# Five engines' loops in a four-stage language-model kernel, written out as straight-line programs

## The chip, the cores and the metric

The kernel runs on one core of one Trainium2 chip. The metric is the device time of one execution in microseconds (us); lower is better. The core has five engines that run their own instruction streams and meet through semaphores: TensorE (PE; its weight loads are shown as PEld), VectorE (DVE), ScalarE (ACT), GpSimd (POOL) and SyncE (SP), which here issues nearly all transfers.

## The reference, cut to what matters

8192 tokens (4 batches of 2048) are embedded, go through a latent attention with 16 heads and a rotary part, then through a mixture of 32 experts with one expert per token.

```python
h = take(weight, token_ids)                       # 4 x 2048 x 256
x = layernorm(h)
ct_q, ct_kv = x @ Wd_q + b, x @ Wd_kv + b
query = heads(ct_q @ Wu_q + b) + heads(rope(ct_q @ Wq_r + b))
key   = heads(ct_kv @ Wu_k + b) + heads(rope(x @ Wk_r + b))
value = heads(ct_kv @ Wu_v + b)
h = h + softmax(query @ key.T / scale) @ value @ Wo + b
xt = layernorm(h)
probs = softmax(xt @ w_router); top1 = argmax(probs)
slot = top1 * C + pos                             # pos: place among the expert's tokens, at most C = 320
y = (silu(buf @ w_gate) * (buf @ w_up)) @ w_down  # per expert, buf holds its tokens
h = h + xt + where(accepted, y[slot] * gate, 0)
```

## The kernel before

The program has four stages, one after the other, each a block in which every engine has its own hand-written stream. What is to be done next on an engine is fixed by that stream alone; the engines meet by semaphore waits that count upwards through a stage.

- **Stage A** (`phase_a`, up to about 294 us of the trace): 16 chunks of 512 tokens, four per batch. Gather, norm, projections, rotary terms. ACT's `split` (L363) writes one part of queries and one of keys per chunk.
- **Stage B** (`phase_b`, to about 3074 us): attention. 16 groups of four heads, two groups to a *step*, so 8 steps. A step has 8 *units* (one group, 512 queries), a unit 64 *tiles* (128 keys of one head, 512 queries). Per tile PE makes the scores (L745) in one of three PSUM banks, ACT takes their exponential (L843), PE weighs the values (L762). About one and a third units ahead, PE makes the same scores once more (L714) and DVE reduces them to row maxima (L858, 32 reductions of 128x1024 per unit). Early in every unit ACT copies the finished sum of the unit before out of PSUM (L823), so that the starts of L823 mark the units.
- **Stage C** (`phase_c`, to about 3326 us): output projection, second norm, router and token slots, 16 chunks again. DVE's `compare` (L1252) runs once per chunk.
- **Stage D** (`phase_d`, to the end): 16 pairs of experts, four pairs to a step. Per pair PE does gate and up (L1489, in two halves, with the transposes L1478 of the next pair between them) and down (L1499, 5 blocks of 128 token slots).

In all four stages each of the five streams is a loop over batches (A, C) or steps (B, D), with the last one written out behind it, since it has less to do. In B the first step is written out too. So A and C run three of their four batches in the loop, D three of its four steps, and B six of its eight (steps 1 to 6, between the written-out steps 0 and 7). Python unrolls what stands inside such a loop: the loop body of one step of B has 512 tiles.
The loops are `with eng.Fori(first, end) as step`. In C and D one helper, `loops(eng, ...)`, writes them for all five engines. For example, on PE in stage B:

```python
                step_of(0, True, False)
                with pe.Fori(1, STEPS - 1) as step:
                    step_of(step, False, False)
                step_of(STEPS - 1, False, True)
```

Of the kernel before, what the change touches and what calls it, by code (L numbers as in the profile page):

```python
# [16 lines left out]
BATCH, SEQ, DM = 4, 2048, 256  # L17
# [43 lines left out]
def phase_a(nc, dram, out):  # L61

    with ExitStack() as ctx:
# [81 lines left out]
        with nc.Block() as block:  # L145
            @block.sync
            def _(sp):
# [49 lines left out]
            def _(pool):  # L197
# [51 lines left out]
                with pool.Fori(0, BATCH - 1) as b:  # L249
                    for k in range(CPB):  # L250
                        chunk(b, k, False)
# [4 lines left out]
            def _(pe):  # L256
# [69 lines left out]
                with pe.Fori(0, BATCH - 1) as b:  # L326
                    for k in range(CPB):
                        chunk(b, k, False)
# [4 lines left out]
            def _(act):  # L333
# [43 lines left out]
                with act.Fori(0, BATCH - 1) as b:  # L377
                    for k in range(CPB):
                        chunk(b, k, False)
# [4 lines left out]
            def _(dve):  # L384
# [60 lines left out]
                with dve.Fori(0, BATCH - 1) as b:  # L445
                    for k in range(CPB):
                        chunk(b, k, False)
# [4 lines left out]
def phase_b(nc, dram, out):  # L452
# [11 lines left out]
    STEPS = QUADS // 2  # L464
# [31 lines left out]
    with ExitStack() as ctx:  # L496
# [63 lines left out]
        with nc.Block() as block:  # L560
            @block.sync
            def _(sp):
# [86 lines left out]
                with sp.Fori(1, STEPS - 1) as step:  # L649
                    step_of(step, False, False)  # L650
# [6 lines left out]
            def _(pool):  # L657
# [31 lines left out]
                with pool.Fori(1, STEPS - 1) as step:  # L689
                    step_of(step, False, False)  # L690
# [4 lines left out]
            def _(pe):  # L695
# [108 lines left out]
                with pe.Fori(1, STEPS - 1) as step:  # L804
                    step_of(step, False, False)
# [6 lines left out]
            def _(act):  # L812
# [33 lines left out]
                with act.Fori(1, STEPS - 1) as step:  # L846
                    step_of(step, False, False)
# [4 lines left out]
            def _(dve):  # L852
# [36 lines left out]
                with dve.Fori(1, STEPS - 1) as step:  # L889
                    step_of(step, False, False)  # L890
# [28 lines left out]
def phase_c(nc, dram, out, experts):  # L919
# [4 lines left out]
    with ExitStack() as ctx:  # L924
# [110 lines left out]
        with nc.Block() as block:  # L1035
            @block.sync
            def _(sp):
# [52 lines left out]
                loops(sp, chunk)  # L1090
# [5 lines left out]
            def _(pool):  # L1096
# [39 lines left out]
                loops(pool, chunk)  # L1136

            @block.tensor
            def _(pe):
# [54 lines left out]
                loops(pe, chunk)  # L1194

            @block.scalar
            def _(act):
# [11 lines left out]
                loops(act, chunk)  # L1209

            @block.vector
            def _(dve):
# [123 lines left out]
                loops(dve, chunk)  # L1336

def phase_d(nc, dram, out, experts):
# [9 lines left out]
    with ExitStack() as ctx:  # L1349
# [47 lines left out]
        def loops(eng, pair):  # L1397
            with eng.Fori(0, STEPS - 1) as s:
# [5 lines left out]
        with nc.Block() as block:  # L1404
            @block.sync
            def _(sp):
# [17 lines left out]
                loops(sp, pair)  # L1424
# [4 lines left out]
            def _(pool):  # L1429
# [36 lines left out]
                loops(pool, pair)  # L1466

            @block.tensor
            def _(pe):
# [47 lines left out]
                loops(pe, pair)  # L1517

            @block.scalar
            def _(act):  # L1520
# [20 lines left out]
                loops(act, pair)  # L1541

            @block.vector
            def _(dve):
# [24 lines left out]
                loops(dve, pair)  # L1569
# [76 lines left out]
```

## Time and profile before

| what | value |
|---|---|
| median of the 3 timed runs | 3721.45 us (3713.33 to 3727.41) |
| the profiled execution's own time | 3699.95 us |
| its span, first to last instruction | 3698.2 us |
| PE / DVE / ACT / POOL busy | 91% / 80% / 66% / 18% of the span |
| mean granted TensorE clock | 0.937 of full speed (2.4 GHz) |
| instructions recorded | 81405 |
| stage A / B / C / D | about 294 / 2780 / 251 / 372 us |

How to read it: a row of the profile gives an engine, a line of the kernel, the tiles written and read, how often and how long.
### The profile page before, as it was taken

What the parts mean: (1) busy time and instruction counts of PE and PEld (TensorE: products, weight loads), DVE (VectorE), ACT (ScalarE), POOL (GpSimd) and SP (SyncE); (2) the same over time, 40 slices, a digit from 0 to 9 for tenths busy, and PEclk for the clock granted to TensorE, in tenths of its full rate; (3) what the DMA queues carried; (4) which work ended last, traced back from release to release, by engine and by line L of the source; (5) the groups of instructions that cost most, each with busy time, mean ns of one, the idle gap of its engine ahead of it and who ended that gap; (6) DMA issues with size and microseconds to landing.
All of it is one profiled execution on the core that took longest, in us unless ns stands there. A gap on an engine that the chain in (4) does not pass through costs nothing. (4 is left out here: it accounts for less than half of the span.)

```text
span 3698.2 us, 81405 instructions
## 1 busy us (share of the span) xinstructions
PE 3364.0 (91%) x27520; PEld 1443.8 (39%) x27520; DVE 2950.7 (80%) x3192; ACT 2445.8 (66%) x4516; POOL 656.3 (18%) x871
## 2 busy tenths in 40 slices
PE   7994999999999999999999999999999995756778
PEld 3441333333333333333333333333333334644555
DVE  5776899999989989997999899999999954762122
ACT  3430888888878878886888788888888881001111
POOL 7870000000000000000000000000000002554454
PEclk9995999999999999997999899999999997767889
DMA  6884202121111202020211111120202004673342
GB/s 209 257 253 93 53 16 63 24 50 36 43 36 38 59 15 59 20 59 14 60 35 39 36 42 37 39 59 14 65 16 58 14 19 133 179 226 114 122 132 67
DMA packets 239227, 268.32 MB, mean 73 GB/s; under 512 B 50587, under 2 KB 170948, under 8 KB 235496
## 3 DMA queue, kind: packets, MB, share of 16 engines
q1 hardware_dynamic: 223488, 233.77, 23.4%
q0 software_dynamic: 15360, 29.50, 2.7%
q8 instruction: 238, 3.90, 0.5%
q14 instruction: 141, 1.16, 0.1%
HBM read 159.56 MB, written 111.88 MB: 73 GB/s over the span
## 5 line engine op out<-in xcount | busy, mean ns | idle before, releaser
L858 DVE TENSOR_REDUCE max_parts<-ps_m 128x2 f32<-128x1024 f32 x2048 | 2490.1, 1224 | 204.2 <-PE ps_m L714 191.3
L843 ACT ACTIVATE probs<-ps_s 128x512 f32<-128x512 f32 x4096 | 2215.5, 596 | 344.8 <-PE ps_s L745 276.0
L745 PE MATMUL ps_s<-queries,keys 51*128 51x512 f32 x4096 | 1529.8, 457 | 59.8 <-ACT probs L843 36.8
L714 PE MATMUL ps_m<-keys,queries 48*128 48x512 f32 x4096 | 1528.8, 459 | 43.9 <-DMA queries<-halves_q 29.6
L762 PE MATMUL ps_o<-probs,vals 128*32 128x256 f32 x16384 | 1330.3, 397 | 0.0
L745 PEld LDWEIGHTS ps_s<-queries,keys 51*128 51x128 f32 x4096 | 621.0, 188 | 924.9 <-issue 853.9
L714 PEld LDWEIGHTS ps_m<-keys,queries 48*128 48x128 f32 x4096 | 611.6, 190 | 95.9 <-DVE max_parts L858 52.8
L762 PEld LDWEIGHTS ps_o<-probs,vals 128*32 128x32 f32 x16384 | 324.9, 108 | 751.3 <-issue 749.8
L678 POOL TENSOR_TENSOR heads_out<-weighted,recip_rows 128x512 f32<-128x512 f32 x64 | 82.2, 1284 | 2308.2 <-DMA recip_rows<-recip_rows_dram 2308.2
L1553 DVE TENSOR_TENSOR hidden<-ps_u,silu 128x320 f32<-128x320 f32 x64 | 31.4, 492 | 218.0 <-PE ps_u L1489 158.7
L1532 ACT ACTIVATE silu<-ps_g 128x320 f32<-128x320 f32 x64 | 27.8, 437 | 164.1 <-PE ps_g L1489 149.2
L1147 PE MATMUL ps_p<-w_o,att_t 128*128 128x256 f32 x256 | 88.7, 521 | 33.8 <-DMA att_t<-att 29.9
L1200 ACT ACTIVATE rows_t<-ps_tc 128x1024 f32<-128x1024 f32 x16 | 16.4, 1024 | 145.3 <-PE ps_tc L1157 89.3
L1478 PE MATMUL ps_td<-ident_d,rows_d 128*128 128x128 f32 x160 | 26.8, 304 | 91.5 <-issue 59.2
L1526 ACT ACTIVATE rows_td<-ps_td 128x512 f32<-128x512 f32 (+1 forms) x48 | 24.0, 525 | 127.4 <-DMA token_no<-in_tokens 81.2
L1489 PE MATMUL ps_g<-rows_td,w_gate 128*128 128x320 f32 x256 | 101.9, 556 | 0.6 <-ACT rows_td L1526 0.6
L1499 PE MATMUL ps_y<-w_down,hidden 128*64 128x256 f32 x640 | 88.8, 385 | 1.8 <-DVE hidden L1553 1.8
L409 DVE SCALAR_TENSOR_TENSOR full<-ps_r,b_cols,sums 128x512 f32<-128x512 f32 x64 | 45.1, 747 | 56.5 <-POOL sums L239 40.0
L363 ACT ACTIVATE parts<-full 128x1024 fp32r<-128x1024 f32 x32 | 33.8, 1057 | 84.0 <-DVE full L409 47.9
L1448 POOL DMA_INDIRECT out<-result,tokens_d x80 | 80.2, 1003 | 49.0 <-DVE result L1560 37.1
L1147 PEld LDWEIGHTS ps_p<-w_o,att_t 128*128 128x128 f32 x256 | 68.7, 275 | 49.4 <-issue 35.1
L1432 POOL DMA_INDIRECT rows_d<-rows,tokens_d x80 | 81.2, 1015 | 34.3 <-issue 22.3
(104 smaller groups left out, 1812.5 us busy)
## 6 DMA issues: line engine op xcount, KB each, us to landing
rows<-rows_c SPq DMA_DIRECT2D x16, 1032.0 KB, 6.5
vext<-val SPq DMA_DIRECT2D x64, 256.0 KB, 4.2
halves_q<-parts SPq DMA_DIRECT2D x64, 256.0 KB
halves_k<-parts SPq DMA_DIRECT2D x64, 256.0 KB
keys<-halves_k SPq DMA_DIRECT2D x32, 512.0 KB
queries<-halves_q SPq DMA_DIRECT2D x128, 128.0 KB
vals<-vext SPq DMA_DIRECT2D x32, 512.0 KB
recip_rows<-recip_rows_dram SPq DMA_DIRECT2D x64, 256.0 KB
```

What stands on the lines that cost most here:

```text
L409: dve.scalar_tensor_tensor(full[:, x, eo, :], ps_r[:, 2 + eo, :], b_cols[:, 4 + 4 * x + eo:5 + 4 * x + eo], sums[:, x, eo, :], ALU.add, AL ...
L678: pool.tensor_tensor(heads_out[:, lu % 2, :], weighted[:, lu % 2, :], recip_rows[:, lu % 2, :], ALU.mult).then_inc(heads_ok, 1)
L714: mm = pe.matmul(ps_m[m % 2][:, h, :], queries_r[rows, par, qt, p, t * P:(t + 1) * P], keys_r[rows, par, p, c * 512:(c + 1) * 512], start= ...
L745: pe.matmul(ps_s[bank][:], keys_r[rows, par, p, k * P:(k + 1) * P], queries_r[rows, par, qt, p, :], start=True, stop=True).then_inc(scores ...
L762: mm = pe.matmul(ps_o[32 * j:32 * j + 32, cols], vals[:, par, k, VW * j:VW * (j + 1)], probs[:, (n + j) % RING, cols], start=k == 0 and ha ...
L843: act.activation(probs[:, n % RING, :], ps_s[bank][:], ACT.Exp, scale=SCALE).then_inc(probs_ok[bank], 1)
L858: dve.tensor_reduce(max_parts[:, lu % 2, :, p, t, c], ps_m[m % 2][:], AX.X, ALU.max).then_inc(maxima_ok[m % 2], 1)
L1147: mm = pe.matmul(ps_p[:, t // 2, t % 2 * DM:(t % 2 + 1) * DM], att_t[:, k % 2, d, t * P:(t + 1) * P], w_o[:, d, :], start=d == 0, stop=d = ...
L1432: pool.indirect_dma_start(rows[:, k, i, :], None, dram["rows"], bass.IndirectOffsetOnAxis(ap=tokens[:, k, i:i + 1], axis=0), bounds_check= ...
L1448: pool.indirect_dma_start(out, bass.IndirectOffsetOnAxis(ap=tokens[:, k, i:i + 1], axis=0), result[:, k % 2, i, :], None, bounds_check=T - ...
L1489: mm = pe.matmul(bank[m][:, 0:CAP], w[:, k, KD * e + d, m * P:(m + 1) * P], by_half[:, :, e, :], start=d == 0, stop=d == KD - 1)
L1499: mm = pe.matmul(ps_y[n % 2][e * HALF:(e + 1) * HALF, 0:DM], hidden[:, k % 2, e, f, i * HALF:(i + 1) * HALF], w_down[:, k, (FF // P) * e + ...
```

## The change

Every `Fori` becomes a Python `range`, so that all batches and steps are written out, for all five engines in all four stages. Nothing else is changed: the order of the work on each engine, the tiles, the waits and what they wait for are the same. With the step a number, counts and addresses are constants in the instruction.

```diff
@@ phase_a, on all five engines @@
-                with sp.Fori(0, BATCH - 1) as b:
+                for b in range(BATCH - 1):
                     for k in range(CPB):
                         chunk(b, k, False)
...
@@ phase_b, on all five engines @@
                 step_of(0, True, False)
-                with pe.Fori(1, STEPS - 1) as step:
+                for step in range(1, STEPS - 1):
                     step_of(step, False, False)
                 step_of(STEPS - 1, False, True)
...
@@ phase_c @@
-        def loops(eng, chunk):
-
-            with eng.Fori(0, BATCH - 1) as b:
+        def loops(chunk):
+
+            for b in range(BATCH - 1):
                 for k in range(CPB):
                     chunk(b, k, False)
...
-                loops(sp, chunk)
+                loops(chunk)
...
@@ phase_d @@
-        def loops(eng, pair):
-            with eng.Fori(0, STEPS - 1) as s:
+        def loops(pair):
+            for s in range(STEPS - 1):
                 for k in range(RING):
                     pair(s, k, False)
```

On PE in stage B, the end of the loop body before, and behind it what follows once the loop is left (step 7). ISA and REGISTER_ALU rows compute a register or wait for one semaphore; `ps_s0` to `ps_s2` are the three score banks, `ps_m0` and `ps_m1` the two for the maxima:

```order
L714 MATMUL ps_m1<-keys,queries 128x512 x2
L736 ISA
L745 MATMUL ps_s0<-queries,keys 128x512
L762 MATMUL ps_o<-probs,vals 32x256 x4
L804 REGISTER_ALU
L804 COMPARE_AND_BRANCH
L745 MATMUL ps_s0<-queries,keys 128x512
L714 MATMUL ps_m0<-keys,queries 128x512 x2
```

The same place now, from step 1 to step 2:

```order
L745 MATMUL ps_s2<-queries,keys 128x512
L714 MATMUL ps_m1<-keys,queries 128x512 x2
L745 MATMUL ps_s0<-queries,keys 128x512
L762 MATMUL ps_o<-probs,vals 32x256 x4
L745 MATMUL ps_s0<-queries,keys 128x512
L714 MATMUL ps_m0<-keys,queries 128x512 x2
L745 MATMUL ps_s1<-queries,keys 128x512
```

The branch back to the head of the body is gone between two steps, and the register instructions ahead of a score (L736) and of the maxima (L704) with it; the matmuls stand in the same order.

On PE in stage D, two of the five blocks of the down projection in the loop before (with the waits; a name behind "waits" is that of the first semaphore in the program with that number, since the stages reuse them):

```order
L1495 REGISTER_ALU [waits ids_in1]
L1497 ISA [waits rot_ps_q]
L1499 MATMUL ps_y<-w_down,hidden 64x256 [waits val_ps]
L1499 MATMUL ps_y<-w_down,hidden 64x256
L1497 ISA
L1499 MATMUL ps_y<-w_down,hidden 64x256 [waits val_ps]
L1499 MATMUL ps_y<-w_down,hidden 64x256
L1495 REGISTER_ALU
L1497 ISA [waits rot_ps_k]
```

And now:

```order
L1499 MATMUL ps_y<-w_down,hidden 64x256 [waits val_ps,rot_ps_q,ids_in1]
L1499 MATMUL ps_y<-w_down,hidden 64x256
L1499 MATMUL ps_y<-w_down,hidden 64x256 [waits val_ps]
L1499 MATMUL ps_y<-w_down,hidden 64x256
L1499 MATMUL ps_y<-w_down,hidden 64x256 [waits val_ps,rot_ps_k]
```

Three register instructions per block are gone; the waits stand with the matmul itself.

## Rows read from the trace of the kernel before

**Rows 1.** The page: span, and busy time of each engine

```profile
span 3698.2 us, 81405 instructions
...
PE 3364.0 (91%) x27520; PEld 1443.8 (39%) x27520; DVE 2950.7 (80%) x3192; ACT 2445.8 (66%) x4516; POOL 656.3 (18%) x871
```

**Rows 2.** View of line L823 in five stretches: one copy per unit, first and last start

```profile
L823 ACT ACTIVATE weighted<-ps_o x7: 597/597/598, 413.2 to 660.2; 128x512 f32<-128x512 f32 x7
L823 ACT ACTIVATE weighted<-ps_o x2: 597/598/598, 660.2 to 702.1; 128x512 f32<-128x512 f32 x2
L823 ACT ACTIVATE weighted<-ps_o x50: 597/597/598, 660.2 to 2740.7; 128x512 f32<-128x512 f32 x50
L823 ACT ACTIVATE weighted<-ps_o x7: 597/597/598, 1083.7 to 1330.9; 128x512 f32<-128x512 f32 x7
L823 ACT ACTIVATE weighted<-ps_o x7: 597/597/597, 2740.7 to 2987.7; 128x512 f32<-128x512 f32 x7
```

**Rows 3.** Units by stretch: length, busy PE, PEld, DVE, ACT, POOL, then clock, DMA

```profile
697.40:738.80 41.40, 40.77 (x388) 15.05 (x385) 39.00 (x34) 35.41 (x66) 2.16 (x5) 1.00 0.17 36
...
1029.90:1079.20 49.30, 47.67 (x387) 17.06 (x385) 39.03 (x34) 35.50 (x66) 2.17 (x5) 0.83 0.13 30
1079.20:1120.20 41.00, 40.37 (x387) 15.05 (x385) 39.08 (x35) 35.40 (x66) 2.16 (x5) 1.00 0.28 63
...
1712.50:1769.10 56.60, 55.63 (x387) 19.20 (x385) 39.16 (x34) 35.48 (x66) 2.17 (x5) 0.69 0.11 26
```

**Rows 4.** Timeline of PE where step 1 turns into step 2

```profile
1029.26 0.49 PE L745 MATMUL ps_s<-queries,keys 51*128 51x512 f32 x1 [2.51 <-issue]
...
1032.15 0.58 PE L745 MATMUL ps_s<-queries,keys 51*128 51x512 f32 x1 [1.48 <-issue]
```

**Rows 5.** PE's loop branches in B and in D: count, ns min/median/max, first and last start

```profile
L804 PEldq COMPARE_BRANCH  x6: 83/3690/3873, 1025.6 to 2734.2; - x6
...
L1398 PEldq COMPARE_BRANCH  x3: 76/208/223, 3435.3 to 3618.2; - x3
```

**Rows 6.** Instruction packets, MB: step 2, step 7, stages A, C, D

```profile
q8 instruction: 30, 0.49, 0.6%
...
q8 instruction: 24, 0.39, 0.5%
...
q8 instruction: 3, 0.05, 0.1%
...
q8 instruction: 4, 0.07, 0.1%
...
q8 instruction: 5, 0.08, 0.1%
```

**Rows 7.** View of line L363, two per chunk: stage A in the loop, and behind it

```profile
L363 ACT ACTIVATE parts<-full x25: 1057/1057/1063, 37.6 to 230.9; 128x1024 fp32r<-128x1024 f32 x25
...
L363 ACT ACTIVATE parts<-full x5: 1057/1057/1057, 230.9 to 262.6; 128x1024 fp32r<-128x1024 f32 x5
```

**Rows 8.** View of line L1252, one per chunk: stage C in the loop, and behind it

```profile
L1252 DVE TENSOR_TENSOR below_top<-ps_lc,top x13: 279/279/283, 3107.6 to 3272.9; 128x128 f32<-128x128 f32 x13
...
L1252 DVE TENSOR_TENSOR below_top<-ps_lc,top x3: 279/279/280, 3272.9 to 3299.8; 128x128 f32<-128x128 f32 x3
```

**Rows 9.** The chain that ended last, stage D's down projections (start, us)

```profile
3361.50 5.54 PE ps_y L1499 x39
...
3477.16 5.52 PE ps_y L1499 x39
...
3501.32 5.54 PE ps_y L1499 x39
...
3613.60 5.54 PE ps_y L1499 x39
...
3634.21 5.18 PE ps_y L1499 x40
```

**Rows 10.** DMA issues of the page: KB each, median us from issue to landing

```profile
out<-rows_c SPq DMA_DIRECT2D x16, 512.0 KB, 9.8
```

More of the change, by code:

```diff
@@ L324, in chunk @@
                     content(b, k, 1)
-                with pe.Fori(0, BATCH - 1) as b:
+                for b in range(BATCH - 1):
                     for k in range(CPB):
@@ L375, in chunk @@
                         normalise(*((b, k + 2) if k + 2 < CPB else (b + 1, k + 2 - CPB)))
-                with act.Fori(0, BATCH - 1) as b:
+                for b in range(BATCH - 1):
                     for k in range(CPB):
@@ L444, in _ @@
                 bv_twice = b_v[:].rearrange("p (a h d) -> p a h d", a=1, d=HD).to_broadcast([P, 2, HEADS, HD])
-                with dve.Fori(0, BATCH - 1) as b:
+                for b in range(BATCH - 1):
                     for k in range(CPB):
@@ L648, in _ @@
                 step_of(0, True, False)
-                with sp.Fori(1, STEPS - 1) as step:
+                for step in range(1, STEPS - 1):
                     step_of(step, False, False)
@@ L688, in _ @@
                 step_of(0, True, False)
-                with pool.Fori(1, STEPS - 1) as step:
+                for step in range(1, STEPS - 1):
                     step_of(step, False, False)
@@ L803, in _ @@
                 step_of(0, True, False)
-                with pe.Fori(1, STEPS - 1) as step:
+                for step in range(1, STEPS - 1):
                     step_of(step, False, False)
@@ L845, in _ @@
                 step_of(0, True, False)
-                with act.Fori(1, STEPS - 1) as step:
+                for step in range(1, STEPS - 1):
                     step_of(step, False, False)
@@ L888, in _ @@
                 step_of(0, True, False)
-                with dve.Fori(1, STEPS - 1) as step:
+                for step in range(1, STEPS - 1):
                     step_of(step, False, False)
@@ L1025, in nxt @@
             return (b, k + by) if k + by < CPB else (b + 1, k + by - CPB)
-        def loops(eng, chunk):
-            with eng.Fori(0, BATCH - 1) as b:
+        def loops(chunk):
+            for b in range(BATCH - 1):
                 for k in range(CPB):
@@ L1422, in pair @@
                     load_tokens(s + 1, k)
-                loops(sp, pair)
+                loops(pair)
                 for i in range(2):
@@ L1465, in _ @@
                 pool.wait_ge(rows_set, RING)
-                loops(pool, pair)
+                loops(pair)
             @block.tensor
@@ L1515, in pair @@
                         down(s, k, i)
-                loops(pe, pair)
+                loops(pair)
             @block.scalar
@@ L1540, in _ @@
                 copy_t(0, 0)
-                loops(act, pair)
+                loops(pair)
             @block.vector
@@ L1567, in pair @@
                         add(s, k, i)
-                loops(dve, pair)
+                loops(pair)
 def build(nc, dram, out, phases="ABCD"):
```

9 lines of the change are left out of this document (4 added, 5 removed).

## The prediction, made before the changed kernel ran

> **What bounds the kernel now.** I first read the page [rows 1]: PE is busy for 91% of the span, DVE for 80%, and 81405 instructions were recorded, of which those of the five engines in the row make 63619; the other 17786 are transfers issued by SP and the register, wait and branch instructions that this change is about. A share over the whole span says little, so the second view goes by stage. Stage B is three quarters of the time, and its pace shows in the starts of L823, one per unit [rows 2]. The written-out step 0 takes (660.2 - 413.2) / 6 = 41.17 us per unit, the written-out step 7 (2987.7 - 2740.7) / 6 = 41.17 us, and the six unit starts inside one pass of the loop (1330.9 - 1083.7) / 6 = 41.20 us. The reader is to see two things there. First, the trace of before already holds both kinds of code doing the same work side by side. Second, inside a pass the register instructions cost next to nothing: 0.03 us of 41.2. What bounds a unit is DVE, busy 39.0 of 41.4 us [rows 3], and it has no more to do in the one code than in the other.
>
> The third view asks where the loop is slow. From 660.2 to 2740.7 there are 49 units, 2080.5 us [rows 2]; at 41.17 us they would be 2017.3. So 63.2 us are lost, and not inside the passes. They are lost around the five turns back to the head of the body. PE's branch there takes 3690 ns at the median and 3873 at most, against 83 where the loop is left, once in six [rows 5]. In the timeline of the first turn [rows 4] PE is idle for 2.51 us ahead of the matmul at 1029.26, and once more, for 1.48 us, ahead of 1032.15. Behind that the granted clock falls: the first unit of step 2 has a mean clock of 0.83 and takes 49.3 us, that of step 4 has 0.69 and 56.6 us, while the second unit of step 2 is back at 1.00 and 41.0 [rows 3]. The unit behind the entry into the loop, which no turn back precedes, has 1.00 and 41.4 us. The stall ahead of the fall is idle time of PE; the fall to the lower of the two levels (1.2 GHz) then makes PE, and not DVE, the slower engine for part of a unit. What PE waits for in the branch is hinted at by the instruction packets [rows 6]: step 2 reads 30 packets on PE's queue, step 7 24. Part of the six is the longer code of the loop, part is read afresh after the jump.
>
> **The change part by part.** *Stage B, turns back.* Five taken branches go, with the stall and the fall of the clock behind each: 63 us, 12.6 each. What is late next is DVE's reduction again, at 41.2 us per unit, as in steps 0 and 7; nothing else in the stage has to move faster than it already does there. A new step also begins in straight code, and that is not quite free: across the border from step 0 to step 1, which no turn back precedes, the distance is 702.1 - 660.2 = 41.9 us [rows 2], 0.7 longer, and the first unit behind it 41.4 [rows 3], 0.2 longer. Seven borders cost between 0 and 5 us; part of the 0.7 is the entry into the loop itself, so I take 2. Term: 61 us, bounds 58 to 63. The bounds carry over to another execution only roughly, since the fall lasts differently each time (49.3 us against 56.6 for the same unit).
>
> *Stage B, register instructions.* 0.03 us on 48 units, already in the 49 units above. Their cover is DVE: PE's sequencer computes while the matmuls queued ahead of it run. Were DVE faster, they would have to be weighed anew.
>
> *Stage A.* 12 chunks in the loop take (230.9 - 37.6) / 12 = 16.11 us, the next two, written out, (262.6 - 230.9) / 2 = 15.85 [rows 7]. The second of these two has less to gather, so I take only part of the difference: 0.1 on 12 chunks, 1 us, bounds 0 and 3.
>
> *Stage C.* 12 chunks in the loop take (3272.9 - 3107.6) / 12 = 13.78 us, two written out (3299.8 - 3272.9) / 2 = 13.45 [rows 8]: 0.33 on 12 is 4 us. The written-out batch loads no further embedding rows, so part of that is not the loop's. I take 2; bounds 0 and 4. The branches of PE there cost what they cost in D, about a fifth of a us [rows 5], on two turns.
>
> *Stage D.* The chain lies on PE. In the loop a down projection is 5.54 us on the chain, in the written-out step 5.18 [rows 9]; three register instructions stand between its blocks in the loop and none behind it. 0.36 on 12 pairs is 4 us, which I take. The bounds are wide, since pairs of the same code take different times: (3501.32 - 3477.16) = 24.16 us for one, (3634.21 - 3613.60) = 20.61 for another, (3634.21 - 3361.50) / 12 = 22.73 on average. If the straight code made every pair like the faster, 25 us would go; if like the slower, 17 would come. I keep both for the range.
>
> *SP and POOL* lose the register instructions ahead of their transfers; nothing is moved past anything in their queues, and a transfer can only be issued earlier, by a fraction of a us. That is hidden in B behind DVE and in D behind PE; it counts nothing here and can shift collisions in C, inside its bounds.
>
> **The sum** against the profiled execution's own time, 3699.95 us: 61 + 1 + 2 + 4 = 68, so 3632. The timed runs had a median of 3721.45, 21.5 us above it. If that distance is fixed, the changed kernel's median is 3653; if it came of longer falls of the clock behind the five turns, which vary, it goes too and the median is near 3632. I see no reason in the trace for the second beyond the variation of rows 3, so I put the forecast near the first: 3650 us, 1.9% below.
>
> **The rivals.** *1. Only the stall goes, the clock falls all the same.* Then 5 x 3.69 = 18 us and the 7 of the other stages go, 25: 3696. For it: the mean clock over a unit behind a turn is 0.83 once and 0.69 another time [rows 3], though the branches are nearly alike [rows 5], so the fall and the stall are loosely tied. Against it: in the unit behind the entry into the loop, where nothing stalls, the clock stays at 1.00 [rows 3].
>
> *2. The loss belongs to the turn of a step, not to the branch.* With a new step come new keys, queries and values, and a late one would show as the same idle PE. Then B keeps its time and 7 us go: 3714. Against it: the entry into the loop turns a step too, and its unit takes 41.4 us [rows 3]; the idle time ahead of 1029.26 is put to issue, to no transfer [rows 4]. The Trainium skill would come out near here: "Advanced Engine Details and Errata", section "Control Flow Timing", gives about 108 ns for a compare-and-branch, so that five turns in B would be worth an estimated half us in all and this change nothing. The trace agrees for D's branches (208 ns, of the same order) and not for B's (3690 ns); the measurement decides.
>
> *3. Pairs in D become like the fastest.* If the register instructions are what slows PE there, 25 instead of 4 us: 3650 - 21 = 3629. For it: the first written-out pair is the fast one [rows 9]. Against: a pair of the same speed stands in the loop just ahead of it, and the written-out step has fewer transfers beside it.
>
> *4. Slower: new instruction packets on the path in A, C and D.* There a loop body stays at hand: A, C and D read 3, 4 and 5 packets [rows 6] for two bodies (the loop's and the last). Four bodies written out need about twice that, 12 more. In B such packets cost nothing (24 in step 7 at 41.17 us per unit), but there DMA is little used. If each new packet held PE up for as long as a slow transfer of C takes to land, 9.8 us [rows 10], 118 us come: 3650 + 118 = 3768. It turns the sign from (71 + 19) / 12 = 7.5 us per packet. Against it: the last batch of A and of C is straight code read for the first time, and its chunks are not longer than the loop's [rows 7, 8].
>
> *5. The change does not do what it says.* In the compiled program no branch is left between steps, and PE's stream from step 1 to step 2 holds the same matmuls in the same order.
>
> **How the numbers follow.** Forecast 0.84, rival 1 0.04, rival 2 0.04, rival 3 0.05, rival 4 0.03. The likeliest gives the time, 3650. The range reaches down to rival 3 and to a distance that shrinks with the turns, and up to the slow pairs of D: 3650 + 4 + 17 (the 4 no longer gained), and 2 of B's low bound, 3673; below, 3629 of rival 3 and 5 of the distance, 3624. Within 0.5% (18.6 us, about what a measurement of this kernel can tell from no change) lies rival 2; slower, rival 4; rival 1 is just faster, at 0.7%. So faster 0.93, same 0.04, slower 0.03.
>
> **What would show it.** In the profile of the changed kernel the starts of L823 should stand 41.2 us apart from 413 on through all seven borders, none above 42.5; the granted clock should read 1.00 from step 1 to step 7; no branch should stand on PE between steps, and B's packets should be near 24 per step. B then ends some 61 us earlier. A and C should have the chunks of their last batch throughout, and D's down projection 5.2 us in all pairs. I am wrong if a unit at a border still takes 45 us or more, if the clock falls there without a stall, or if PE in C or D shows idle time put to issue in each pair that was not there before.

## The result, and the profile after

The changed kernel has a median of 3568.04 us (3563.38 to 3573.03, 8 runs) against 3722.23 (3713.33 to 3732.34, 8 runs) of the kernel before beside it: a ratio of 0.9587, with an interval of 0.9572 to 0.9602. That is 154 us, more than twice the 71 forecast from the same median, and far below the range. On another chip the ratio is 0.9651 (0.9608 to 0.9694); what goes with the difference is told below.

The profiled execution took 3573.72 us, 126 less than that of before (3699.95). The page [rows 1]:

```profile
span 3571.9 us, 67855 instructions
...
PE 3303.5 (92%) x27520; PEld 1415.2 (40%) x27520; DVE 2956.8 (83%) x3192; ACT 2442.4 (68%) x4514; POOL 655.5 (18%) x871
```

13550 instructions are gone. The counts of PE, DVE and POOL are the same, so none of their work is among them; ACT has two fewer, both loads of its function table in stage D (1.28 us each).

Stage B, line L823, one start per unit: step 0, and the 49 units from its last start to the first of step 7 [rows 2].

```profile
L823 ACT ACTIVATE weighted<-ps_o x7: 597/597/597, 418.7 to 665.7; 128x512 f32<-128x512 f32 x7
L823 ACT ACTIVATE weighted<-ps_o x50: 597/597/597, 665.7 to 2686.2; 128x512 f32<-128x512 f32 x50
```

(665.7 - 418.7) / 6 = 41.17 us per unit, as before. The 49 units take 2020.5 us instead of 2080.5: 60.0 went. This stretch is the yardstick for B below. Two units in the view by stretch [rows 3], the one that holds the border from step 0 to step 1 and the first of step 2:

```profile
698.00:739.60 41.60, 40.69 (x389) 15.05 (x385) 39.20 (x35) 35.35 (x68) 2.15 (x5) 1.00 0.05 16
1025.20:1066.40 41.20, 40.29 (x385) 14.90 (x377) 39.05 (x34) 34.94 (x66) 2.16 (x5) 1.00 0.05 15
```

A border costs 0.4 us, and the unit behind it has the full clock, where before it had 0.83 and took 49.3 us.

Stages A (L363) and C (L1252), the stretch of 12 chunks that stood in the loop [rows 7, 8]:

```profile
L363 ACT ACTIVATE parts<-full x25: 1056/1057/1057, 39.7 to 231.9; 128x1024 fp32r<-128x1024 f32 x25
```

```profile
L1252 DVE TENSOR_TENSOR below_top<-ps_lc,top x13: 281/283/283, 3052.6 to 3214.2; 128x128 f32<-128x128 f32 x13
```

(231.9 - 39.7) / 12 = 16.02 us for 16.11, and (3214.2 - 3052.6) / 12 = 13.47 for 13.78: 1.1 and 3.7 us. Instruction packets [rows 6], in step 2 of B and in the stages A, C and D:

```profile
q8 instruction: 24, 0.39, 0.5%
...
q8 instruction: 5, 0.08, 0.1%
...
q8 instruction: 6, 0.10, 0.2%
...
q8 instruction: 10, 0.16, 0.3%
```

A, C and D read nine more than before, about what four written-out bodies need, and lost no time by it.

Stage D is the surprise. The view by stretch of PE alone (length, busy, clock, DMA share, GB/s), from the first down projection to the end of the span, first before, then after:

```profile
3361.40:3698.20 336.80, 264.14 (x1261) 0.89 0.35 110
```

```profile
3301.80:3571.90 270.10, 238.18 (x1261) 0.99 0.45 138
```

66.7 us went there, with the same matmuls. (The four stages give 131.5 us; the profile as a whole has 126, since B begins 5.5 us later than before, at 418.7 for 413.2.) The chain that ended last has a down projection of 5.19 us, or 4.53 behind a first piece of 1.01, where the loop's were 5.54 [rows 9]:

```profile
3301.87 5.19 PE ps_y L1499 x40
...
3318.88 4.53 PE ps_y L1499 x36
...
3336.48 4.53 PE ps_y L1499 x36
...
3508.28 4.53 PE ps_y L1499 x36
```

The pairs begin 17.6 us apart (3336.48 - 3318.88), and the twelve that stood in the loop (3508.28 - 3301.87) / 12 = 17.20 on average, not 22.73. Little of the gain is thus in the projection. PE's waits over D say where it is (in us, times, longest), first of before, then of after:

```profile
PE ps_td L1478 <- issue: 59.2, 13, 6.1
PE ps_y L1499 <- DVE hidden L1553: 1.8, 1, 1.8
```

```profile
PE ps_y L1499 <- DVE hidden L1553: 13.9, 9, 1.7
PE ps_td L1478 <- issue: 2.8, 11, 0.3
```

Once in a pair PE stood still ahead of the last two transposes of the next pair's rows (L1478), up to 6.1 us; 56 of these 59 us are gone. One such pair in the timeline of before:

```profile
3482.61 2.42 PE L1489 MATMUL ps_g<-rows_td,w_gate 128*128 128x320 f32 x8
3484.87 2.32 PE L1489 MATMUL ps_u<-rows_td,w_up 128*128 128x320 f32 x8
3487.03 1.04 PE L1478 MATMUL ps_td<-ident_d,rows_d 128*128 128x128 f32 x8
3494.16 0.69 PE L1478 MATMUL ps_td<-ident_d,rows_d 128*128 128x128 f32 x2 [6.10 <-issue]
3494.65 4.47 PE L1489 MATMUL ps_g<-rows_td,w_gate 128*128 128x320 f32 x8
```

ACT in the same place, and the view by stretch from the stand-still on:

```profile
3484.85 0.44 ACT L1532 ACTIVATE silu<-ps_g 128x320 f32<-128x320 f32 x1 [9.51 <-PE ps_g L1489]
3487.08 0.44 ACT L1532 ACTIVATE silu<-ps_g 128x320 f32<-128x320 f32 x1 [1.80 <-DMA token_no<-in_tokens]
3493.51 0.60 ACT L1526 ACTIVATE rows_td<-ps_td 128x512 f32<-128x512 f32 x1 [5.99 <-DMA token_no<-in_tokens]
```

```profile
3482.60:3488.10 5.50, 5.46 (x25) 1.00 0.56 187
3488.10:3494.20 6.10, 0.04 (x1) 0.84 0.84 272
3494.20:3501.30 7.10, 7.10 (x19) 0.66 0.11 31
```

The transposes wait, by line 1476, for ACT's copy (L1526) of the first rows, and 3493.51 + 0.60 is 3494.11. The copy itself waits for nothing but the transposes: the DMA that its row names is an earlier user of the same semaphore number. So ACT comes late because PE's results do: the two activations of one half, with four gate matmuls between them, follow each other by 2.23 us. Behind the start of the hole the clock falls to its lower level, and the eight gate matmuls take 4.47 us instead of 2.32. The same place after, PE, and then ACT:

```profile
3398.13 1.04 PE L1478 MATMUL ps_td<-ident_d,rows_d 128*128 128x128 f32 x8
3399.42 0.44 PE L1478 MATMUL ps_td<-ident_d,rows_d 128*128 128x128 f32 x2 [0.25 <-issue]
3399.69 2.32 PE L1489 MATMUL ps_g<-rows_td,w_gate 128*128 128x320 f32 x8
```

```profile
3395.10 0.44 ACT L1532 ACTIVATE silu<-ps_g 128x320 f32<-128x320 f32 x1 [8.89 <-PE ps_g L1489]
3396.18 0.44 ACT L1532 ACTIVATE silu<-ps_g 128x320 f32<-128x320 f32 x1 [0.64 <-issue]
...
3400.97 0.44 ACT L1532 ACTIVATE silu<-ps_g 128x320 f32<-128x320 f32 x1 [0.70 <-issue]
3403.39 0.44 ACT L1532 ACTIVATE silu<-ps_g 128x320 f32<-128x320 f32 x1 [1.98 <-PE ps_g L1489]
```

The hole is 0.25 us, no fall follows, and the activations of the first half are 1.08 us apart. Those of the second half are 2.42 apart, at a granted clock of 1.00 as well: PE's results come late in straight code too, but there behind the copy, where no hole follows. How busy the DMA engines are does not decide it alone: their share is 0.56 from 3482.6 to 3488.1 before, and 0.70 from 3393.7 to 3399.2 after, where the first half keeps its pace.

PE's records put the end of the eight transposes of before at 3488.07, while the copy that needs the first of them started at 3493.51. The Trainium skill ("Perfetto Trace Analysis", section "Tensor Engine Instruction (MATMUL, LD_WEIGHTS)") says that the recorded end of a TensorE instruction is an estimate and no measurement. The trace agrees, with 5.4 us here: what PE takes is read from those who wait for it.

### The profile page after: what moved, and what is told of

Same layout as the page of the kernel before. It is cut to its first block and busy times, and to the rows that moved or that the text cites. A ratio compares the mean times of both kernels' runs of the same rounds, so it can differ in the third digit from the quotient of the medians.

```text
span 3571.9 us, 67855 instructions
## 1 busy us (share of the span) xinstructions
PE 3303.5 (92%) x27520; PEld 1415.2 (40%) x27520; DVE 2956.8 (83%) x3192; ACT 2442.4 (68%) x4514; POOL 655.5 (18%) x871
## 5 line engine op out<-in xcount | busy, mean ns | idle before, releaser
L745 PE MATMUL ps_s<-queries,keys 51*128 51x512 f32 x4096 | 1511.9, 452 | 40.9 <-ACT probs L843 37.4
L762 PE MATMUL ps_o<-probs,vals 128*32 128x256 f32 x16384 | 1313.6, 393 | 0.0
L745 PEld LDWEIGHTS ps_s<-queries,keys 51*128 51x128 f32 x4096 | 611.9, 186 | 894.2 <-issue 821.3
L1499 PE MATMUL ps_y<-w_down,hidden 128*64 128x256 f32 x640 | 88.7, 383 | 15.2 <-DVE hidden L1553 13.9
L363 ACT ACTIVATE parts<-full 128x1024 fp32r<-128x1024 f32 x32 | 33.8, 1057 | 81.8 <-DVE full L409 58.9
L247 POOL TENSOR_TENSOR parts<-full,parts 128x1024 fp32r<-128x1024 f32 x32 | 75.6, 2363 | 37.4 <-ACT parts L363 37.0
L823 ACT ACTIVATE weighted<-ps_o 128x512 f32<-128x512 f32 x64 | 38.2, 597 | 62.4 <-PE ps_o L762 62.4
L1489 PE MATMUL ps_g<-rows_td,w_gate 128*128 128x320 f32 x256 | 79.2, 454 | 0.5 <-issue 0.5
```

The lines of the kernel that those rows point to most:

```text
L247: pool.tensor_tensor(parts[:, k % 2, x, 1].bitcast(F32R), full[:, x], parts[:, k % 2, x, 0], ALU.subtract).then_inc(low_ok[x], 1)
L745: pe.matmul(ps_s[bank][:], keys_r[rows, par, p, k * P:(k + 1) * P], queries_r[rows, par, qt, p, :], start=True, stop=True).then_inc(scores ...
L762: mm = pe.matmul(ps_o[32 * j:32 * j + 32, cols], vals[:, par, k, VW * j:VW * (j + 1)], probs[:, (n + j) % RING, cols], start=k == 0 and ha ...
L1489: mm = pe.matmul(bank[m][:, 0:CAP], w[:, k, KD * e + d, m * P:(m + 1) * P], by_half[:, :, e, :], start=d == 0, stop=d == KD - 1)
L1499: mm = pe.matmul(ps_y[n % 2][e * HALF:(e + 1) * HALF, 0:DM], hidden[:, k % 2, e, f, i * HALF:(i + 1) * HALF], w_down[:, k, (FF // P) * e + ...
```

## The experiments

All start from the changed kernel unless told otherwise. They ran on several chips, each time beside the kernel before, whose median on that chip stands in the table: rows with the same one are of one chip. "49 units" is B's yardstick, "D" goes from the first down projection to the end of the span, with the mean clock over it; these come from the profiled execution.

| kernel, loops put back | before beside it | median | ratio, interval | 49 units | D | clock in D |
|---|---|---|---|---|---|---|
| none (first comparison) | 3722.2 | 3568.0 | 0.9572 to 0.9602 | 2020.5 | 270.1 | 0.99 |
| D, all five | 3655.1 | 3587.3 | 0.9783 to 0.9849 | | 294.1 | 0.97 |
| D, PE | 3655.1 | 3563.5 | 0.9716 to 0.9779 | | 267.9 | 0.99 |
| D, the other four | 3655.1 | 3574.7 | 0.9752 to 0.9812 | | 280.2 | 0.98 |
| D, PE's registers, no turn | 3655.1 | 3564.3 | 0.9718 to 0.9783 | | 268.4 | 0.99 |
| the kernel before | 3701.1 | 3710.8 | 0.9999 to 1.0051 | 2083.0 | 331.0 | 0.89 |
| none | 3701.1 | 3575.2 | 0.9608 to 0.9694 | 2020.6 | 273.0 | 0.99 |
| B, PE | 3701.1 | 3623.0 | 0.9751 to 0.9841 | 2076.4 | 267.4 | 0.98 |
| B, the other four | 3701.1 | 3584.9 | 0.9620 to 0.9724 | 2033.0 | 272.1 | 0.99 |
| D, all five | 3707.9 | 3637.2 | 0.9779 to 0.9838 | | 338.8 | 0.89 |
| D, ACT and DVE | 3707.9 | 3573.0 | 0.9608 to 0.9674 | | 281.3 | 0.97 |
| D, SP and POOL | 3707.9 | 3582.7 | 0.9634 to 0.9693 | | 284.9 | 0.97 |
| before, hint on PE in B | 3707.9 | 3682.9 | 0.9895 to 0.9946 | 2066.0 | 340.5 | 0.88 |
| D, PE | 3656.9 | 3564.7 | 0.9710 to 0.9777 | | 272.1 | 0.98 |
| D, the other four | 3656.9 | 3576.6 | 0.9754 to 0.9834 | | 280.1 | 0.98 |
| D, PE, ACT, DVE | 3656.9 | 3572.3 | 0.9735 to 0.9800 | | 277.1 | 0.98 |
| D, PE, SP, POOL | 3656.9 | 3577.4 | 0.9749 to 0.9837 | | 280.3 | 0.99 |
| D, the other four | 3653.3 | 3575.6 | 0.9743 to 0.9839 | | 280.0 | 0.99 |
| before, hints on PE and DVE in B | 3653.3 | 3620.0 | 0.9879 to 0.9948 | 2041.2 | 290.8 | 0.97 |

### Stage D: which loop

```diff
-        def loops(pair):
-            for s in range(STEPS - 1):
+        def loops(pair, eng=None, once=False):
+            if eng is not None and not once:
+                with eng.Fori(0, STEPS - 1) as s:
+                    for k in range(RING):
+                        pair(s, k, False)
+            else:
+                for s in range(STEPS - 1):
...
-                loops(pair)
+                loops(pair, sp)
```

The last two lines stand once for each engine named; `once` is true in no run. All five:

> The changed kernel with the loop of stage D put back on all five engines; A, B and C stay straight. The profile of the changed kernel says that D lost 67 us (336.8 to 270.1 from the first down projection to the end). If that gain is the loop's in D, this kernel has a median near 3630 (3568 + 62) and pairs of 20 to 24 us in the loop. If D's gain came from elsewhere (from what the straight stages ahead of it leave behind), it stays near 3570 with pairs of 16 to 18 us.

Measured: 3587.3, D 294.1, 24 us more than the 270.1 of the changed kernel, pairs of 17.4 to 22.9 us. So D's loops do cost D its time, but here only a third of the 67. PE's alone, and the other four alone:

```diff
@@ phase_d, @block.tensor
-                loops(pair)
+                loops(pair, pe)
```

> Only PE has its loop back in D; SP, POOL, ACT and DVE stay straight. Theory P: what costs D its time is on PE itself, the register instructions ahead of its waits or its two turns back, through the granted clock. Then this kernel comes out like the one with all five loops, 3620 to 3635, with the clock at half speed once in most pairs of the loop. Theory O: it is the other engines' register instructions, ahead of SP's and POOL's transfers or ACT's and DVE's waits, that make PE wait. Then it stays within 5 us of 3568 and the clock at 1.00.

> The complement: SP, POOL, ACT and DVE have their loops back in D, PE stays straight. Theory P: within 5 us of 3568, the clock at 1.00 in D. Theory O: 3620 to 3635.

Measured: on this chip PE's loop costs nothing (267.9), the others' 10 us (280.2). Theory P falls here as a theory of PE alone, and O gives less than half of what all five lose together. The register instructions without a turn back:

```diff
+                step_reg = nc.alloc_registers("pe_step", [pe.engine])
-                def pair(s, k, last):
-                    pe.wait_ge(gate_up_in[k], s * 64 + 64)
+                def pair(number, k, last):
+                    s = number
+                    if k == 0 and not last:
+                        nc.regs_mov(step_reg, number)
+                    reg = number if last else nc.snap(step_reg, min_val=0, max_val=STEPS - 2)
+                    pe.wait_ge(gate_up_in[k], reg * 64 + 64)
...
-                        down(s, k, i)
+                        down(reg, k, i)
```

> No loop anywhere, but PE takes its step number in D from a register in the first three steps, so that the register instructions ahead of its waits are there as in the loop, in code that is written out and never turns back. Theory P splits here. P1, the register instructions do it: 3620 to 3635, as with PE's loop. P2, the turn back to the head of the loop does it (two turns in D, a stall and a fall of the clock behind each): within 5 us of 3568. Theory O: within 5 us of 3568 as well.

Measured: 268.4. Neither PE's register instructions nor its two turns cost anything alone, on a chip where all five loops cost 24 us.

### Is it the chip?

The kernel before stood at 3655 beside these four and had stood at 3722. So it and the changed kernel were run again, without an edit:

> The kernel before, unchanged, for its profile on the chip on which the runs of D were made: there its timed runs have a median of 3655, against 3722 beside the first comparison, while kernels near the changed one stay near 3565. If the chips differ in how deep and how long the clock falls, B loses less than the 55 us between the two first profiles or D less than the 67, and the half clock of both adds up to less. If only D differs, D takes some 294 us, as in the kernel with the five loops in D, and B again 2696. If only B differs, D takes 337 and B near 2655.

> The changed kernel, unchanged, on the same chip as its neighbours here. If its time does not hang on the chip: 3563 to 3573, a ratio near 0.976 to a kernel before of 3655. If it gains on this chip as the kernel before did: 3500 to 3540.

Measured on a chip where the kernel before stands at 3701 to 3711: its D takes 331.0 with a clock of 0.89, its 49 units 2083.0. The changed kernel has 3575.2 and 273.0. So the changed kernel differs little between the two chips on which it ran (3568.0 and 3575.2), while the kernel before stands anywhere from 3653 to 3722. The kernel with D's five loops tells whether that is D:

```diff
@@ phase_d, each of the five engines
-                loops(pair)
+                loops(pair, eng)
```

> The kernel with the five loops back in D alone, a second time, as the reference for the next two and to see how far D's loss hangs on the chip: on the chip of its first run it was some 22 us over its neighbours (3587 against 3564) while the kernel before stood at 3655; on the next chip, where the kernel before stood at 3706, D took 331 us in its profile against 273 in the changed kernel's. If the loss in D goes with the chip, this one lies 22 to 65 us above 3570, more the higher the kernel before stands. If B or C ahead of D is what makes the loss in D (B is straight here), it stays near 3590 wherever the kernel before stands.

Measured: 3637.2, D 338.8, with A, B and C straight. In the view by stretch of PE over D, on the first chip and on this one:

```profile
3288.80:3582.90 294.10, 248.23 (x1261) 0.97 0.40 126
```

```profile
3289.60:3628.40 338.80, 263.50 (x1261) 0.89 0.35 110
```

Six profiles have D's five loops. Where the kernel before stands at 3653 or 3655, D takes 290.8 and 294.1 at 0.97; where it stands at 3701 to 3722, 331.0 to 340.5 at 0.88 or 0.89. Between the two runs above the difference of 45 us in D is most of the 50 between their medians, and it goes with the clock in D. Straight, D takes 267.4 to 273.0 on the two chips where that was run, both of the kind on which the loops cost much; with PE's loop or registers alone it takes 267.9 to 272.1 on two of the other kind.

### Stage D: the chain or the transfers

On the chip where D loses 69 us, two halves:

```diff
@@ phase_d, @block.scalar and @block.vector
-                loops(pair)
+                loops(pair, act)
...
-                loops(pair)
+                loops(pair, dve)
```

> Only ACT and DVE have their loops back in D; PE, SP and POOL stay straight. With the first run of the four others at 12 us (D 280 against 268) without PE's. Theory V: it is the register instructions ahead of the waits of ACT and DVE, which stand in the chain PE, ACT, DVE, PE of a pair: this kernel takes all of those 12 us or more, D 280 or over. Theory T: it is the ones ahead of the transfers of SP and POOL: D stays within 3 us of the changed kernel's 270.

```diff
@@ phase_d, @block.sync and @block.gpsimd
-                loops(pair)
+                loops(pair, sp)
...
-                loops(pair)
+                loops(pair, pool)
```

> The complement in D: only SP and POOL have their loops back; PE, ACT and DVE stay straight. Theory V: D within 3 us of 270. Theory T: 280 or over, with the transfers of weights or rows issued later in a pair.

Measured: 281.3 and 284.9. Against the 270.1 of the straight D on the first chip, each half costs 11 to 15 us, by its own way, and neither theory takes the whole. PE's waits over D, ACT and DVE first, then SP and POOL, then all five on the same chip (L1478 is L1488 here, L1499 is L1509):

```profile
PE ps_y L1509 <- DVE hidden L1563: 19.8, 13, 2.2
PE ps_td L1488 <- issue: 4.6, 11, 1.8
```

```profile
PE ps_td L1488 <- issue: 18.3, 13, 2.2
PE ps_y L1509 <- DVE hidden L1563: 12.5, 11, 1.9
```

```profile
PE ps_td L1488 <- issue: 55.0, 12, 6.1
PE ps_td L1488 <- ACT rows_td L1536: 7.8, 2, 7.5
```

With ACT's and DVE's loops PE waits longer ahead of the down projection (19.8 us for 13.9), and ACT loads its function table three times in D for once, 2.6 us more; with SP's and POOL's it is the hole ahead of the transposes that opens (18.3 for 2.8). With all five the hole has 63 us, far more than the 23 of the two halves together, and the clock has fallen with it. The same question with PE's loop beside them, on a chip where D loses little:

```diff
@@ phase_d, @block.tensor, beside those of the two halves
-                loops(pair)
+                loops(pair, pe)
```

> Only PE's loop back in D, a second time, beside the three next ones on one chip. If PE's register instructions alone cost nothing wherever they run: D within 3 us of 270. If the first run was cheap only because of its chip (D lost 24 us there with all five loops, against 67 on others): D over 300.

> The loops of SP, POOL, ACT and DVE back in D, a second time. Theory S (a sum): ACT with DVE cost 11 us, SP with POOL 14, so the four cost some 25 and PE's the rest, D near 295 here and near 310 in the PE run ahead. Theory J (joint): the loss needs PE's loop and another's together, D 280 to 290 here as in the first run, and only kernels with PE's loop and another's reach 320 or more.

> PE, ACT and DVE have their loops back in D: all engines in the chain of a pair, none of those that issue transfers. Theory J with the chain: D 320 to 340, nearly all of the loss. If it is the transfers that must come late beside PE's register instructions: D under 290.

> PE, SP and POOL have their loops back in D, ACT and DVE stay straight. Theory J with the chain: D under 295 (14 us as without PE's). With the transfers: 320 to 340.

Measured: 272.1, 280.1, 277.1 and 280.3. PE's loop makes neither half dearer than it was without it on the other chip, and both halves without PE's make 280, no more than one. Theory S falls by its own numbers, 295 and 310. Theory J's 320 is not reached either, but this chip is of the kind on which all five loops cost little. ACT's starts show something of J all the same. In the twelve pairs from the second on, the two activations of the first half stand more than 1.35 us apart nine times with the loops of PE, SP and POOL, three times with the four without PE's, once with PE, ACT and DVE, and never with PE's alone; with all five it is nine times in the run that lost 24 us. So it is PE's loop beside SP's and POOL's that makes PE's results late ahead of the copy, here without a loss of time beyond the others'. The four others once more, for a chip on which D loses much:

```diff
@@ phase_d, all but @block.tensor
-                loops(pair)
+                loops(pair, eng)
```

> The loops of SP, POOL, ACT and DVE back in D, PE straight, a third time. What it tells hangs on the chip. Where the kernel before stands near 3655: D 280 again. Where it stands near 3708: D 280 to 290 if PE's loop is needed for the fall of the clock in each pair, over 320 if the other four are enough.

It fell on a chip with the kernel before at 3653, and D took 280.0 again. Whether four loops are enough where all five cost 69 us stays open, and so does what PE's loop costs there, alone or beside a half: no run has it.

### Stage B: whose turn

```diff
@@ phase_b, @block.tensor
-                for step in range(1, STEPS - 1):
+                with pe.Fori(1, STEPS - 1) as step:
                     step_of(step, False, False)
```

> The changed kernel with only PE's loop back in stage B (one body of six passes, five turns back). Theory P (the prediction's): the loss in B is PE's taken branch, 3.7 us each, and the fall of the clock behind it. Then B loses 55 to 65 us, the median is near 3625, and the first unit behind each turn takes 46 to 57 us. Theory O: the turns of the other four engines make PE late. Then it stays within 5 us of the changed kernel.

```diff
@@ phase_b, the same on all but @block.tensor
-                for step in range(1, STEPS - 1):
+                with eng.Fori(1, STEPS - 1) as step:
                     step_of(step, False, False)
```

> The complement: SP, POOL, ACT and DVE have their loops back in B, PE stays straight. Theory P: within 5 us of the changed kernel, the clock at 1.00 through B. Theory O: 55 to 65 us slower than it. From D, where the other engines' register instructions cost some 12 us over 12 pairs without PE's, a third way: a small loss, spread evenly, of up to 1 us per unit (48 us in all).

Measured against 3575.2 on the same chip: PE's loop alone 3623.0, 48 us slower, the 49 units 55.8 longer; the other four 3584.9, the 49 units 12.4 longer. PE's turn is enough by itself, as theory P had it. The small loss from the others is not spread evenly, as the third way had it: it stands at the turns. The two units at the first turn take 45.4 and 45.7 us by the starts of L823, at a clock of 0.94 and 0.87; those at the other four take 42.6 to 42.8 at 1.00, where the straight border has 41.6. What the branch waits for is tried on the kernel before, with a hint at the head of PE's loop that names the branch at its end:

```diff
-                with pe.Fori(1, STEPS - 1) as step:
+                with nc.Fori(1, STEPS - 1, engines=[pe.engine], hint_back_edge=True) as step:
```

PE's branches, with PE's loop alone (without a hint) and with the hint [rows 5]:

```profile
L804 PEldq COMPARE_BRANCH  x6: 83/3470/3877, 1026.7 to 2731.4; - x6
```

```profile
L804 PEldq COMPARE_BRANCH  x6: 88/360/410, 1027.5 to 2721.1; - x6
```

The stall is gone, 3.5 us to 0.36. Nothing but the hint was added, so nearly all of it was the fetch of the code at the loop's head. The time is not: 3682.9, 25 us less than before and not 45 to 60, and the 49 units still take 2066.0. The timeline of DVE at the second turn shows the rest:

```profile
1368.03 2.36 DVE L858 TENSOR_REDUCE max_parts<-ps_m 128x2 f32<-128x1024 f32 x2 [2.59 <-issue]
```

```diff
-                with dve.Fori(1, STEPS - 1) as step:
+                with nc.Fori(1, STEPS - 1, engines=[dve.engine], hint_back_edge=True) as step:
```

> The kernel before with the hint at the head of the loop in B on PE and on DVE; all loops and all register instructions stay. If the two stalls, PE's in the branch and DVE's behind it, are what B loses: no unit over 44 us behind a turn, the clock at 1.00 from 400 to 3000 but for chance, B near 2645, and 45 to 60 us less than the kernel before, a ratio near 0.986 (PE's hint alone gave 0.992). If the clock falls at a turn for another reason (ACT's turn, the wait of PE at a new step), units of 45 to 55 us remain and the ratio stays near 0.992.

DVE at the same turn, and PE's view by stretch over the first units behind the second, the third and the fifth turn:

```profile
1359.22 1.23 DVE L858 TENSOR_REDUCE max_parts<-ps_m 128x2 f32<-128x1024 f32 x1 [0.51 <-PE ps_m L714]
```

```profile
1360.80:1403.40 42.60, 41.75 (x377) 0.96 0.17 35
1694.30:1735.40 41.10, 40.09 (x377) 1.00 0.17 36
...
2358.50:2406.30 47.80, 47.35 (x377) 0.82 0.15 31
```

Of five units behind a turn three take 41.10 us, one 42.60 and one 47.80. DVE's stand-still of 2.59 us is gone with the hint, so it was a fetch as well. The 49 units take 2041.2: against the 2080.5 of the first chip, some 40 of the 60 us are back with every loop and register instruction in place. The kernel before has no profile on this chip; the whole is 3620.0 there, 33 us less than it. The 45 to 60 expected were not reached. Of the 20.7 us that are still lost, 8 stand in the two units with a short and a longer fall, the rest at the turns themselves, some 2.5 us each.

DVE's stall alone does not make the loss: the other four loops, DVE's among them without a hint, cost 12.4 us with PE straight, and all five with a hint on PE 45.5. It takes something on PE beside it, the 0.36 us of its branch or its register instructions; which of them no run tells.

The Trainium skill says in "Runtime: NRT & Kernel Launch", section "Instruction fetch mechanics", that a taken branch whose target lies outside the code at hand has to fetch it before it goes on. The runs agree: 3.5 us in B's long body, 0.2 in D's short one [rows 5], 0.36 with the hint. The 108 ns that the Trainium skill has for a compare-and-branch ("Advanced Engine Details and Errata", section "Control Flow Timing") are of the order of the branch that leaves the loop (83 ns), not of this one.

## Why the prediction was wrong

**Stage D, the step that failed.** The term of 4 us was worked out from the down projection alone, 0.36 us on 12 pairs, and its upper bound of 25 from the fastest pair of the loop. 66.7 us went. What the term left out is PE's wait ahead of the last two transposes, 59.2 us in the trace of before and 2.8 after, and the slower clock that goes with it (0.89 in D, then 0.99). The prediction said that the chain lies on PE, and its signs of being wrong named only new idle time of PE put to issue; this idle time was there already and stood in no term. The pace that the straight code would have stood in the trace of before, as it did for B: the written-out step's later projections on the chain that ended last.

```profile
3652.72 4.53 PE ps_y L1499 x36
...
3667.62 5.18 PE ps_y L1499 x40
...
3681.62 3.47 PE ps_y L1499 x24
```

From 3634.21 [rows 9] to 3681.62 three pairs take 47.41 us, 15.8 each, against 22.73 in the loop: 83 us on 12 pairs, and less for the weights that the last step does not load: the same twelve pairs take 17.20 in the changed kernel. The prediction read only the pair that ends at the first of these rows (20.61 us), and put the difference down to fewer transfers. It compared whole units in B and one operation of a pair in D. Rival 3 named D's pairs, but its bound was set from inside the loop and its cause, register instructions on PE, is not shown: PE's alone cost nothing (267.9, 268.4, 272.1), though on chips where the kernel before stands at 3655 and 3657, and all five cost 24 us on the first of them.

The prediction also put the loops of SP and POOL at nothing, since their instructions were to be hidden in D behind PE. They are not: with these two loops alone D takes 284.9, some 15 us more than straight, and PE's wait ahead of the transposes is 18.3 us.

**Stage B, right in size and place.** Term 61, bounds 58 to 63; the 49 units lost 60.0, borders are 0.4 us, the clock is 1.00 behind each. That PE's turn makes it is shown by PE's loop alone, 55.8 of these 60. The prediction did not see DVE's stall in the same place; it showed only when PE's was taken away. Rival 1, the fall without the stall, was half borne out by that: with PE's branch at 0.36 us the 49 units still lost 45.5, with DVE's stall in place, and 20.7 with DVE's gone too. Rival 2 falls.

**Stages A and C, right:** 1.1 us (term 1, bounds 0 to 3) and 3.7 (term 2, bounds 0 to 4). **Rival 4** falls: the packets came, nine, at no cost. Rival 5 falls.

**The distance between the profile and the timed runs** was the second choice that failed. I held the 21.5 us for fixed. But the changed kernel's timed median lies 6 us below its own profiled execution (3568.0 against 3573.7), and in the second profile of the kernel before there is no distance at all (3710.78 profiled, 3710.79 at the median). It was how one execution fell out. With 67 in place of 4 the sum is 131: 3569 against the profiled time, where the measurement is, and 3590 by the distance I held for fixed. One row bears on the 22 us: the last unit of B, by the starts of L823, in PE's view by stretch, in the first profile of the kernel before and in its second:

```profile
3026.60:3059.90 33.30, 32.48 (x312) 1.00 0.06 18
```

```profile
3027.60:3079.10 51.50, 50.67 (x312) 0.54 0.04 12
```

The second has 18.2 us more, at about half the clock. Six of the twenty profiles have this fall, that of the changed kernel on the second chip among them: it comes and goes from one execution to the next, with loops and without. Whether the timed runs of before had it, no trace shows.

What stays open: why PE's results come late at a granted clock of 1.00 in D, in the first half of most pairs when PE's, SP's and POOL's loops are there; whether the hole makes the clock fall, as their order in the rows suggests; which loops are needed where all five cost 69 us; and why some chips answer with a fall of the clock in nearly each pair and others seldom. What is shown: the loss sits in D's loops, the loops of two to four engines cost 7 to 15 us in the runs made, and the rest goes with the hole and the clock.

## What to carry to other kernels

Where a kernel holds a loop and the same work written out, compare whole periods of the two in every stage, and not one operation of the period. A wait put to issue that comes back once per period, with a lower clock behind it, is a cost to be forecast and not noise. Where a loop's body is long, look for the stall at the turn on each engine that the path needs, also where the branch itself is short; a hint at the head of the loop on two engines brought back some 40 of 60 us of that stage (33 of the whole) without writing anything out.

## What the runs showed of the hardware

- A taken branch of PE cost 3.4 to 3.9 us in the long body of B and 0.36 to 0.41 with a hint; DVE's branch is recorded with 63 ns, and DVE still stood for 2.59 us behind it, until it had a hint too.
- The same program differs from chip to chip by 45 us in one stage: D with loops takes 291 to 294 us at a mean clock of 0.97 on two, 331 to 341 at 0.88 or 0.89 on three others, while the straight one stays at 267 to 273 on the two chips where it ran, both of the slower three.
- In D the results of two groups of four gate matmuls come 1.08 us apart by those who wait for them in one place, and 2.23 (before) or 2.42 (after) in another, all at a granted clock of 1.00. The granted clock does not tell all of PE's pace.
- The last unit of B takes 33.3 us at a granted clock of 1.00 in fourteen profiles, and 18 to 20 us more at 0.52 to 0.54 in the other six, of kernels with loops and without.
